# Two float32 matmuls on the identity behind each pair of score matmuls, ahead of an attention loop

## The chip, the cores and the metric

The kernel runs on one core of a Trainium2 chip. The metric is the device time of one execution in microseconds (us), as a median of several runs. The core has five engines with a queue of instructions each: TensorE (PE, with its weight loads shown apart as PEld), VectorE (DVE), ScalarE (ACT), GpSimd (POOL) and SyncE (SP), which here issues most of the DMAs. The engines wait for one another on semaphores. A matmul writes to PSUM, of which there are eight banks of 128 partitions x 512 float32.

## The reference

```python
# x: (4, 512, 256), ctx_1024: (4, 1024, 256); 16 heads of 16
x = x + xattn(layernorm(x), ctx_1024, ctx_1024, Wq, bq, Wo, bo)
x = x + ffn(layernorm(x), wg1, bg1, wg2, bg2, We, be)

# xattn: q, k and v are all projected with the same Wq
qp, kp, vp = (t @ Wq.T + bq for t in (q, k, v))        # split in 16 heads
attn = softmax(qp @ kp.T / sqrt(16))                    # per batch and head, 512 x 1024
out = (attn @ vp) @ Wo.T + bo

# ffn: a router of 20 experts, the two with the largest probability are used
h = gelu(x @ wg1 + bg1)
probs = softmax((h @ wg2 + bg2)[:, :20])
y = sum over e of gate_e * (x @ We_e + be_e)            # gate_e is 0 but for the top two
```

## The kernel before

The work has three parts. `project` turns and projects the tokens of the four batches, and stores queries, keys and values, each as a rounded high part and the rest, in DRAM. `attend_and_feed` computes the attention, and then the experts' layer for the four batches (PE line L1271, VectorE line L1060).

The attention goes over 4 batches x 4 groups of 4 heads. The scores are computed twice. The first time they have the queries on the partitions (`scores`, L1149): an item is a pair of matmuls of 48 rows, one on partitions 0 to 47 and one on 64 to 111, into two of the banks 3 to 6, and VectorE reduces both to maxima (`reduce`, L917). A group has `ITEMS` = 16 items. From the maxima of a group `split_max` (L923 to L931), a transpose on PE (`turn_max`, L1155), a copy by ScalarE (L812) and four small transfers by SyncE (`place_max`, L722) make two more rows of `q_stack`. The second time the scores have the keys on the partitions and those two rows take the maximum off (`keyed`, L1174); ScalarE takes the exponentials (L830), and `weigh` (L1184) multiplies them with the values, in plain float32, four matmuls of 17 weight columns at a time.

In the attention loop a unit is a quarter of a group: eight keyed matmuls in five portions, four items of scores for a later group between them, and two `weigh`, of which one belongs to the unit before. Two items are in flight: PE waits on `scores_read` before it writes an item's banks again.

The change lies ahead of this loop, where PE computes the scores of the first group (16 items) and half of the second (8 items), with `turn_max(1)` ahead of the third of these. Before it, PE waits for the first group's stack (`stack_loaded[0]`) and runs one matmul (L1278). After it, the loop's first keyed matmul waits for `max_placed`, the landing of the first group's maxima:

```python
keyed(unit, g, uu, 0)      # behind: if uu == 0: pe.wait_ge(max_placed, 64 * (NG * b + g + 1))
```

SyncE's queue around it, in order: the loads of the stacks of groups 1 to 3 (L86 queries, L91 keys, L94 values), `bo_row`, the four transfers of `place_max(1, 0)`, the raw weights of the first three pairs of experts (L117), `x_again`, and small constants. The loads of a later batch's stack wait for `out_done` of the loop.

`ident` is a 128 x 128 float32 identity that `project` fills; PE's transposes use it throughout. `KEYED` is bank 0, which `keyed` writes and ScalarE reads from the loop on. `psum[:, KEYED, 0:P]` is 128 of its 512 columns.

Of the kernel before, what the change touches and what calls it, by code (L numbers as in the profile page):

```python
# [13 lines left out]
P = 128  # L14
# [33 lines left out]
def wait(eng, sem, value):  # L48

    if not isinstance(value, int) or value > 0:  # L50
        eng.wait_ge(sem, value)
# [444 lines left out]
def attend_and_feed(nc, psum, ident, wo_t, wg1_t, w_t, q_stack, k_stack, v_stack, stack_loaded, load_stack,  # L496
# [22 lines left out]
    with ExitStack() as ctx:  # L519
# [124 lines left out]
        KEYED, SINGLE, MAXB, OUTB = 0, 2, 3, 7  # L644
        FIRST = ITEMS * 3 // 2

        def scored(i):

            return i // 4 % LT, i // 2 % HP, i % 2
# [493 lines left out]
        def _(pe):  # L1143
            def scores(g, i):

                t, h, half = scored(i)
                for u in range(2):
                    held = slice(u * ROWS, u * ROWS + MROW)
                    last = nc.tensor.matmul(psum[:, MAXB + 2 * (i % 2) + u, :], q_stack[held, g, h, t * P:(t + 1) * P],  # L1149
                                            k_stack[held, g, h, half * 512:(half + 1) * 512], start=True, stop=True)  # L1150
                last.then_inc(scores_done, 1)

            def turn_max(count):
                pe.wait_ge(split_ready, count)
                nc.tensor.transpose(psum[0:2 * GH * LT, SINGLE, 0:P], max_split[:].rearrange(  # L1155
                    "p a u h t -> p (a u h t)").bitcast(F32), ident[:]).then_inc(max_turned, 1)
# [106 lines left out]
            def experts(c, p):  # L1263
# [3 lines left out]
                for t in range(LT):  # L1267

                    wait(pe, expert_in, PER * (PAIRS * c + p - 1) + 4 * (t // 2 + 1))
                    for m, (a, w, k) in enumerate(TERMS):  # L1270
# [8 lines left out]
                             stop=True)  # L1279
            for i in range(ITEMS):  # L1280

                wait(pe, scores_read, i - 1)
                scores(0, i)
            pe.wait_ge(stack_loaded[1], 16 * LOADS)
            for i in range(ITEMS // 2):
                if i == 2:
                    turn_max(1)
                pe.wait_ge(scores_read, ITEMS + i - 1)
                scores(1, i)

            def batch(b, first, last):
                for g in range(NG):
                    for uu in range(UNITS):
# [35 lines left out]
                        if uu == 2 and not (last and g == NG - 1):  # L1329
                            pe.wait_ge(exp_done, 5 * unit + 4)  # L1330
                            turn_max(NG * b + g + 2)
# [75 lines left out]
```

## Time and profile before

| | us |
|---|---|
| median of 3 runs | 740.91 |
| lowest and highest | 740.51, 742.38 |
| profiled execution, its own time | 738.33 |
| span of the profiled execution | 736.5 |
| PE busy in it | 672.0 |
| VectorE busy | 562.6 |
| ScalarE busy | 341.4 |

The profile is of one execution. Its rows give times from the start of the span. PEclk is the clock granted to TensorE, as a share of full speed. Ends of matmuls are modelled, and a few matmul records are missing, so starts are surer than busy sums. A line number is that of the program as it is printed above.

### The profile page before, as it was taken

How to read it: one execution, taken by the hardware profiler on the slowest of the kernel's cores; microseconds unless marked ns; L12 is line 12 of the kernel's file. 1: busy time of each engine (PE TensorE's matmuls, PEld its weight loads, DVE VectorE, ACT ScalarE, POOL GpSimd, SP SyncE). 2: the span in 40 equal slices, each digit the busy share in tenths (PEclk: the TensorE clock that was granted, in tenths of full speed). 3: DMA queues.
4: the chain of work that ended last, by engine and by line, in shares of the span. 5: the costliest groups of instructions: out<-in, count | busy, mean ns of one | idle time of the engine just before them, and what ended most of it. 6: DMA issues, size and time to landing. Idle time of an engine off the chain costs nothing.

```text
span 736.5 us, 11371 instructions
## 1 busy us (share of the span) xinstructions
PE 672.0 (91%) x3649; PEld 392.0 (53%) x3649; DVE 562.6 (76%) x1007; ACT 341.4 (46%) x463; POOL 45.8 (6%) x38
## 2 busy tenths in 40 slices
PE   6878467999999999999999998879999999999997
PEld 5767222333333333333333334268888888888885
DVE  4887695889888989988989883178687677768665
ACT  4554004677777777777877886730400200110000
POOL 2000000000000000000000121123501000000000
PEclk9999655999999999999999999989999999999999
DMA  5998995145553345543345020223100000000000
GB/s 174 323 360 256 302 191 146 30 60 89 87 83 56 58 70 88 87 72 62 55 75 87 8 79 17 65 82 125 58 0 30 0 0 29 1 0 28 1 0 28
DMA packets 51780, 61.99 MB, mean 84 GB/s; under 512 B 14434, under 2 KB 37406, under 8 KB 51742
## 3 DMA queue, kind: packets, MB, share of 16 engines
q1 hardware_dynamic: 45406, 55.21, 32.8%
q10 hardware_dynamic: 6336, 6.29, 2.6%
q8 instruction: 21, 0.34, 0.2%
q14 instruction: 17, 0.14, 0.1%
HBM read 39.86 MB, written 21.23 MB: 83 GB/s over the span
## 4 chain that ended last, share of the span: by engine, by line
PE 63%; ACT 10%; DVE 10%; issue 4%; DMA 1%; SPq 0%; DVEq 0%; ACTq 0%
PE psum L1271 29%; PE psum L1174 11%; PE psum L1184 10%; ACT probs L830 9%; DVE max_part L917 8%; PE psum L1149 5%; PE psum L1211 2%; PE psum L1163 2%; DMA q_stack<-max_rows 1%; PE psum L1229 1%; PE psum L1155 1%; PE psum L1198 1%; ACT o_raw L818 1%; DVE total L1060 1%; PE psum L1221 0%
## 5 line engine op out<-in xcount | busy, mean ns | idle before, releaser
L917 DVE TENSOR_REDUCE max_part<-psum 128x2 f32<-128x1024 f32 x256 | 295.4, 1219 | 49.6 <-PE psum L1149 49.0
L830 ACT ACTIVATE probs<-psum 128x1024 f32<-128x1024 f32 (+1 forms) x320 | 259.1, 851 | 99.8 <-PE psum L1174 92.6
L1060 DVE SCALAR_TENSOR_TENSOR total<-psum,gates,total 128x256 f32<-128x256 f32 x320 | 137.4, 479 | 62.7 <-PE psum L1271 58.3
L1174 PE MATMUL psum<-q_stack,w_t 50*128 50x512 f32 x512 | 148.9, 481 | 17.9 <-ACT probs L830 7.3
L1174 PEld LDWEIGHTS psum<-q_stack,w_t 50*128 50x128 f32 x512 | 60.9, 188 | 155.2 <-ACT probs L830 128.6
L1149 PE MATMUL psum<-w_t,q_stack 48*128 48x512 f32 x512 | 124.5, 463 | 14.3 <-DVE max_part L917 8.5
L1184 PE MATMUL psum<-probs,w_t 128*17 128x512 f32 x1024 | 137.3, 608 | 0.0
L1271 PE MATMUL psum<-w_t,x_t 128*128 (+1 forms) x480 | 113.4, 395 | 0.0
L1271 PE MATMUL psum<-w_t,q_stack 128*128 (+1 forms) x480 | 110.5, 390 | 0.0
L1271 PEld LDWEIGHTS psum<-w_t,x_t 128*128 128x128 f32 x480 | 90.3, 190 | 19.0 <-issue 0.2
L1271 PEld LDWEIGHTS psum<-w_t,q_stack 128*128 128x128 f32 x480 | 89.7, 188 | 18.7 <-DVE total L1060 0.2
L1149 PEld LDWEIGHTS psum<-w_t,q_stack 48*128 48x128 f32 x512 | 64.1, 200 | 53.6 <-DVE max_part L917 50.0
L453 PE MATMUL psum<-tok_t,wq_t 128*128 128x512 f32 x144 | 37.1, 413 | 3.0 <-DVE stage L284 2.3
L1184 PEld LDWEIGHTS psum<-probs,w_t 128*17 128x17 f32 x1024 | 17.0, 95 | 36.5 <-issue 24.6
L453 PEld LDWEIGHTS psum<-tok_t,wq_t 128*128 128x128 f32 x144 | 27.6, 196 | 10.4 <-DVE stage L284 3.0
L685 POOL TENSOR_TENSOR w_t<-w_raw,w_t 128x1024 fp32r<-128x1024 f32 x10 | 23.8, 2391 | 79.2 <-ACT w_t L845 79.2
L877 ACT ACTIVATE q_stack<-psum 84x512 fp32r<-84x512 f32 x4 | 2.4, 594 | 52.6 <-PE psum L1245 52.6
L861 ACT ACTIVATE q_stack<-psum 128x512 fp32r<-128x512 f32 x4 | 2.2, 596 | 41.1 <-PE psum L1221 41.1
L274 DVE TENSOR_TENSOR tok_t<-psum,tok_t 128x512 fp32r<-128x512 f32 x24 | 15.4, 682 | 2.9 <-ACT tok_t L364 2.9
L694 POOL TENSOR_TENSOR be_parts<-be_raw,be_parts 20x256 fp32r<-20x256 f32 x1 | 0.7, 724 | 270.9 <-ACT be_parts L884 270.9
L364 ACT ACTIVATE tok_t<-psum 128x512 fp32r<-128x512 f32 x24 | 13.1, 595 | 9.2 <-PE psum L437 6.4
L812 ACT ACTIVATE max_rows<-psum 32x128 f32<-32x128 f32 x16 | 4.0, 252 | 26.2 <-PE psum L1155 26.2
(109 smaller groups left out, 356.3 us busy)
## 6 DMA issues: line engine op xcount, KB each, us to landing
w_t<-k_parts SPq DMA_DIRECT2D x96, 128.0 KB, 4.7
k_parts<-stage SPq DMA_DIRECT2D x16, 512.0 KB, 7.8
q_stack<-q_parts SPq DMA_DIRECT2D x96, 64.0 KB, 3.9
w_raw<-in_L_ffn_We_dram SPq DMA_DIRECT2D x20, 256.0 KB, 4.8
v_parts<-v_stage SPq DMA_DIRECT2D x8, 544.0 KB, 8.9
w_t<-v_parts SPq DMA_DIRECT2D x16, 272.0 KB, 5.7
c_in<-in_ctx_dram ACTq DMA_DIRECT2D x8, 512.0 KB, 7.0
q_parts<-stage SPq DMA_DIRECT2D x8, 512.0 KB, 9.3
```

Of the source, the lines that this page charges most:

```text
L274: nc.vector.tensor_tensor(tok_t[n][:, LO, k, :], psum[:, TURNED[n] + k, :], tok_t[n][:, HI, k, :].bitcast(F32), ALU.subtract).then_inc(tok ...
L453: last = nc.tensor.matmul(psum[:, PROJ + c, :], wq_t[:, w, k, c * P:(c + 1) * P], tok_t[n][:, a, k, :], start=(m == 0), stop=(m == len(TER ...
L685: nc.gpsimd.tensor_tensor(w_t[:, p, LO], w_raw[:, p % RAW].rearrange("p k i o -> p k (i o)"), w_t[:, p, HI].bitcast(F32), ALU.subtract).th ...
L830: nc.scalar.activation(probs[:, uu % 2, at:at + count, :], psum[:, bank:bank + count, :], ACT.Exp, scale=SCALE).then_inc(exp_done, 1)
L917: nc.vector.tensor_reduce(max_part[:, group % 2, 2 * h:2 * h + 2, t, half:half + 1], psum[:, bank:bank + 2, :], AX_X, ALU.max).then_inc(sc ...
L1060: nc.vector.scalar_tensor_tensor(out=total[:, LT * c + u, :], in0=psum[:, EXPERT + u, e * D:(e + 1) * D], scalar=gates[:, c % 2, u, bass.d ...
L1149: last = nc.tensor.matmul(psum[:, MAXB + 2 * (i % 2) + u, :], q_stack[held, g, h, t * P:(t + 1) * P], k_stack[held, g, h, half * 512:(half ...
L1163: last = nc.tensor.transpose(psum[:, bank, t * P:(t + 1) * P], queries[:, :, t], ident[:])
L1174: last = nc.tensor.matmul(psum[:, KEYED + n - at if count == 2 else SINGLE, :], k_stack[held, g, h, st * P:(st + 1) * P], q_stack[held, g, ...
L1184: last = nc.tensor.matmul(psum[32 * j:32 * j + VW, OUTB, :], v_stack[:, g, st, j * VW:(j + 1) * VW], probs[:, uu % 2, GH * s + j, :], star ...
L1211: last = nc.tensor.matmul(psum[:, (SUMS if c else FIRST_SUMS)[h], u * D:(u + 1) * D], attn_t[:, a, k, t * P:(t + 1) * P], wo_t[:, w, k, :] ...
L1271: last = nc.tensor.matmul(psum[:, EXPERT + t, :], x2_t[c % 2][:, a, k, t * P:(t + 1) * P], w_t[:, bass.ds(p, 1), w, k, :], start=(m == 0), ...
```

## The change

PE runs matmuls of the identity with itself, float32, 128 x 128 x 128, whose result nobody reads: two behind each of the 24 items ahead of the loop, and eight behind the last one.

```diff
+            def keep_warm(times):
+
+                for _ in range(times):
+                    nc.tensor.matmul(psum[:, KEYED, 0:P], ident[:], ident[:], start=True, stop=True)
+
...
 
                 wait(pe, scores_read, i - 1)
                 scores(0, i)
+                keep_warm(2)
             pe.wait_ge(stack_loaded[1], 16 * LOADS)
             for i in range(ITEMS // 2):
                 if i == 2:
                     turn_max(1)
                 pe.wait_ge(scores_read, ITEMS + i - 1)
                 scores(1, i)
+                keep_warm(2)
+            keep_warm(8)
```

## Rows read from the trace of the kernel before

**Rows 1.** The page: granted clock in 40 equal slices of the span, in tenths.
```profile
PEclk9999655999999999999999999989999999999999
```

**Rows 2.** Windows: stretch, length, busy us (instructions) of each engine, clock, DMA share, GB/s.
```profile
core 0: us, PE busy (x) PEld busy (x) DVE busy (x) ACT busy (x) POOL busy (x), PEclk, DMA share, GB/s
52.65:56.05 3.40, 1.28 (x10) 1.24 (x11) 3.23 (x8) 1.70 (x5) 0.00 (x0) 1.00 1.05 402
56.05:59.45 3.40, 3.40 (x10) 2.61 (x9) 2.51 (x6) 0.50 (x2) 0.00 (x0) 0.50 1.01 366
...
76.50:79.95 3.45, 0.00 (x0) 0.00 (x0) 0.90 (x2) 0.03 (x1) 0.00 (x0) 1.00 1.02 232
...
82.50:109.50 27.00, 18.71 (x50) 6.84 (x48) 26.11 (x26) 0.27 (x1) 0.00 (x0) 0.50 1.07 249
109.80:114.60 4.80, 0.00 (x0) 0.00 (x0) 1.38 (x2) 0.00 (x0) 0.43 (x2) 0.50 1.04 265
114.70:131.10 16.40, 16.40 (x62) 6.66 (x63) 10.03 (x12) 8.79 (x11) 0.24 (x3) 0.50 0.30 91
131.20:486.00 354.80, 335.23 (x2097) 128.96 (x2094) 289.75 (x346) 267.58 (x350) 15.94 (x8) 1.00 0.37 64
```

**Rows 3.** Timeline of PE in the part ahead of the loop: start, length, idle before.
```profile
82.06 1.61 PE L1149 MATMUL psum<-w_t,q_stack 48*128 48x512 f32 x4
...
85.70 0.80 PE L1149 MATMUL psum<-w_t,q_stack 48*128 48x512 f32 x2 [0.34 <-DVE max_part L917]
...
108.97 0.80 PE L1149 MATMUL psum<-w_t,q_stack 48*128 48x512 f32 x2 [0.34 <-DVE max_part L917]
```

**Rows 4.** Groups of instructions from 82 to 110 us: count, busy, mean, idle before.
```profile
L917 DVE TENSOR_REDUCE max_part<-psum 128x2 f32<-128x1024 f32 x24 | 27.3, 1217 | 5.9 <-PE psum L1149 5.9
```

**Rows 5.** Timeline from the turned maxima to the loop's first keyed matmul.
```profile
102.70 0.27 ACT L812 ACTIVATE max_rows<-psum 32x128 f32<-32x128 f32 x1 [26.17 <-PE psum L1155]
102.99 2.82 SPq L722 DMA_DIRECT2D q_stack<-max_rows  x4
...
114.68 0.80 PE L1174 MATMUL psum<-q_stack,w_t 50*128 50x512 f32 x2 [4.91 <-DMA q_stack<-max_rows]
```

**Rows 6.** The chain that ended last, in order of time: start, length, what.
```profile
105.18 9.46 DMA q_stack<-max_rows
...
115.48 0.43 PE psum L1149 x2
```

**Rows 7.** Windows cut at the units of the loop: the first three, and two later.
```profile
114.68:121.35 6.67, 6.67 (x24) 2.61 (x24) 4.62 (x4) 4.16 (x5) 0.27 (x3) 0.50 0.73 225
121.35:129.67 8.32, 8.32 (x36) 2.91 (x32) 5.25 (x7) 4.05 (x5) 0.00 (x0) 0.50 0.00 0
129.67:135.75 6.08, 5.86 (x38) 2.37 (x35) 4.65 (x4) 4.17 (x6) 0.00 (x0) 0.88 0.00 0
135.75:141.15 5.40, 5.04 (x36) 1.80 (x32) 4.62 (x4) 4.08 (x6) 0.00 (x0) 1.00 0.01 3
...
147.13:152.54 5.41, 5.06 (x36) 1.80 (x33) 4.69 (x5) 4.05 (x5) 0.00 (x0) 1.00 1.06 128
```

**Rows 8.** Timeline of PE: five bursts of matmuls, one at the low clock.
```profile
127.83 1.91 PE L1184 MATMUL psum<-probs,w_t 128*17 128x512 f32 x8
...
134.76 1.05 PE L1184 MATMUL psum<-probs,w_t 128*17 128x512 f32 x8
...
69.44 1.91 PE L466 MATMUL psum<-ident,k_full 128*128 128x128 f32 x16
72.11 3.07 PE L453 MATMUL psum<-tok_t,wq_t 128*128 128x512 f32 x12 [0.77 <-DVE tok_t L274]
...
478.75 1.06 PE L1237 MATMUL psum<-wg_sb,probs 64*128 64x20 f32 x8
```

**Rows 9.** Timeline of PE around its idle time before 54.77 us.
```profile
50.65 1.91 PE L466 MATMUL psum<-ident,k_full 128*128 128x128 f32 x16
54.77 1.09 PE L437 MATMUL psum<-ident,c_in 128*128 128x128 f32 x8 [2.21 <-DVE tok_t L274]
```

## Prediction

> **What bounds the kernel now.** I read the page's clock row first. PE is at work almost everywhere, and PEclk is at full speed except in three early slices (6, 5, 5 tenths) [rows 1]. The busy time by windows says where [rows 2]: TensorE has its higher level (2.4 GHz, shown as 1.00) until the end of the projections, keeps it for a while after the last matmul (the 512-column projections end at 72.11 + 3.07 = 75.18 us, and 76.5 to 79.95 without a matmul still shows 1.00), and is at the lower level (1.2 GHz, shown as 0.50) in the whole part ahead of the attention loop, in the wait behind it, and in the first 16.4 us of the loop. From 131.2 on it is at full speed. So the question of this change is what those 16.4 us cost and whether the added matmuls give them back.
>
> The part ahead of the loop is not bound by PE. A pair of score matmuls takes 0.80 us at the low clock, and then PE idles 0.34 us for VectorE [rows 3]; the 24 reductions run back to back, 27.3 us, 1.14 us apiece [rows 4]. Behind it comes a wait that is bound by neither: the maxima leave ScalarE at 102.97, SyncE issues their four small transfers from 102.99 on, and PE's first keyed matmul starts at 114.68 after 4.91 us idle [rows 5]. The chain of waits puts 9.46 us of it on the last of these transfers in flight [rows 6]; they hold 4 KB each, and the DMA engines are full from 109.8 to 114.6 (share 1.04) [rows 2], so they stand behind the stacks of the groups 2 and 3, issued earlier. In the loop, the low clock costs much. I cut it by units (from the first keyed matmul of one to that of the next) [rows 7]: 6.67 and 8.32 us for the two that ran at 0.50, 6.08 for the one in which the clock rose, 5.40 and 5.41 for plain units at 1.00.
>
> **The added work, and its price.** `keep_warm` is 24 x 2 + 8 = 56 float32 matmuls of 128 weight columns on 128 moving columns. They wait for nothing and write a bank that nobody has read yet; the first keyed matmul overwrites it in order on PE. VectorE, ScalarE, SyncE and the DMAs get nothing.
>
> No row shows this form, so I bound it. A float32 matmul that is no transpose is two records (eight records for four matmuls of `weigh`, 1.91 us at the low clock and 1.05 at the full one) [rows 8], so the change adds 112 records. Per record at full clock: from below, the 16 transposes on the same identity, 1.91 / 16 = 0.12 us; near it, float32 matmuls with 128 weight columns and only 20 moving, 1.06 / 8 = 0.13; from above, the 512-column ones, 3.07 / 12 = 0.26 [rows 8]. With 128 moving columns ours is nearer the small ones: I take 0.13, and 0.25 at the low clock (the two rows of `weigh` differ by 1.8). Two warming matmuls are then 0.52 us warm, 1.0 us cold.
>
> **Ahead of the loop, cold.** The first pairs still run at 0.50. A pair takes 0.43 us of the chain where matmuls follow one another without a wait [rows 6], so a step of PE is 0.43 + 1.0 = 1.43 us against 1.14 for VectorE: PE sets the pace and each step loses 0.3 us. How many? After the gap before 54.77 dense matmuls brought the clock back at 59.45, 4.7 us after PE had resumed [rows 2, 9]; in the loop it took 16.4 us [rows 2]. With PE now without a gap, I take the former: from 82.06 to about 87, three steps, 0.9 us. At the longer end it is eleven steps and 3.4 us.
>
> **Ahead of the loop, warm.** A step is then 0.25 + 0.52 = about 0.8 us of PE under 1.14 us of VectorE; it is hidden by the reduction before it. Every remaining reduction comes about 0.9 us late, `turn_max` and the four transfers too (issued from 103.9 on). That is still not on the path: they queue behind bytes that were issued before 102 in any case, nothing new is issued in between, and the engines are full until 114.6. So I cost this delay at nothing, with a cover of about 7 us (their issue could slip until what lies ahead of them has drained); without that cover it would cost its 0.9 us.
>
> **The tail.** The last pair starts at 108.97 + 0.9, its own two matmuls end 0.3 + 0.5 later, and `keep_warm(8)` adds 16 x 0.13 = 2.1: PE is done at about 112.8, before 114.68. It has 1.9 us idle before the loop instead of 4.91. Cost on the path 0. In general PE has 114.68 - 82.5 = 32.2 us for 24 pairs (0.3 each warm), the transpose (0.4) and 112 records: it is late only from a record price of 0.22 us, and has eaten the whole gain below at 0.27.
>
> Here the Trainium skill speaks against the change: the page "TensorE: Matmul & The Clock Gate", section "Part 3: Packing small matmuls", says that a weight load overlaps matmuls in flight only where their row groups differ. Here all use the full rows. By that, load and stream would add, an estimate of 0.2 us or a little over for a record, and PE would be done just before 114.68: still nothing lost, and no gap left. The 16 transposes in 1.91 us with weight loads on the same rows don't look like it.
>
> **The loop at full clock.** Units 1 and 2 become 5.4 us each. Unit 0 has no `weigh` of a unit before it (1.05 us at full clock), and in a full unit part of that is hidden by the exponentials (4.05 us of ScalarE): between 4.4 and 5.4, I take 4.8. The sum is 6.67 + 8.32 + 6.08 = 21.1 before, 4.8 + 5.4 + 5.4 = 15.6 after: 5.4 us gained (4.8 to 6.0). Nothing behind takes it back: SyncE's loads for the next batch wait on the loop's own `out_done`, and the maxima of the next group go out over idle DMA queues (share 0.00 in unit 2) [rows 7].
>
> The profiled execution takes 738.33 us (span 736.5 and 1.8 around it), 2.6 less than the median of the runs, 740.91. Sum: 738.33 - 5.4 = 732.9; moved to the median, 735.5. A longer cold stretch in the timed runs could be behind these 2.6 us (a cold microsecond of the loop costs about 0.3); the gain would then be up to 8, and the time 733.
>
> **The open point: does the clock hold through 1.9 us?** Two rows pull apart. After 75.18 it held for 4.8 us without any matmul [rows 2, 8]. But PE's idle time from 50.65 + 1.91 = 52.56 to 54.77, 2.21 us, was followed by a fall at 56.05, 1.3 us after PE had resumed with transposes [rows 2, 9]. Our gap is slightly shorter and has dense matmuls before it and fully busy PE behind it. With so little between the two rows it may hold in one run and fall in another.
>
> The same page, section "Part 4: PE-mode transpose", says that transposes don't count as busy in the way matmuls do. By that the gap before 56.05 was in effect well over 3 us, since transposes stood on both sides, and is no precedent for 1.9 us between matmuls; by the bare row it is one. It moves my chance of holding from one half to 0.6. No row here separates the two.
>
> **Rivals.** (A) Forecast: the clock rises in the score part and holds: 735.5. For: the cold loop units; the cover of the DMA wait. (B) It rises, but falls in or just behind the gap. The loop starts cold at 114.68 as now and needs its 16 us again: no gain, 740.9 (739.5 to 742). For it the 2.21 us row. (C) Other sign: the clock stays low through the score part, because pairs on 48 rows with small matmuls between them don't raise it (it did not rise in 27 us of pairs alone, nor in 16 us of the loop). PE then needs 24 x 0.43 + 112 x 0.25 + 0.4 = 38.7 us from 82.5: 121.2, 6.5 us late, and the loop is still cold: 747.4. A record price over 0.27 at full clock ends on the same side. Against: a step has PE without a gap, which raised it within 4.7 us at 59.45. (D) The clock rises late, about 98: the score part ends 3.4 us late, PE is done at 115.3, the loop starts 0.6 late but warm: 736.1, with A's sign.
>
> **How the numbers follow.** A 0.56, D 0.06, B 0.24, C 0.14 (with the dear record in it). A measurement of this kernel tells about 0.3% (2.2 us) from no change. Faster by more: A and D and a little of B, 0.63. Within: 0.23. Slower: 0.14. A's own range is 732.5 to 737 (gain 4 to 8). For 8 in 10 the range must take in B: 732.5 to 742.
>
> **What would show it.** In the profile after: 224 more PE records, half weight loads (two records a matmul); PEclk at 1.00 from about 87; steps of 1.4 us before, 1.14 after; `keep_warm` records 0.13 apart; PE idle 2 us before the first keyed matmul, which still starts near 114.7 on the maxima's transfer; PEclk 1.00 there; units of 4.8, 5.4, 5.4. Wrong would be: a 0.50 again in the gap (B); PEclk 0.50 through the score part, and PE and not a DMA as what the loop's start follows (C); a loop start that moves by the 0.9 us (the cover was thinner).

## The result, and the profile after

The change makes the kernel a little slower, by 1.2%: 749.16 us median of 6 runs (747.8 to 752.29) against 740.9 (740.51 to 742.38), a ratio of 1.0117 with a 95% interval of 1.009 to 1.0143. The forecast was 735.5. The profiled execution took 748.27 us (span 746.5).

The granted clock by slices and the group of the new matmuls, from the page of the kernel after (count, busy, mean ns, idle before):

```profile
PEclk9999655999999999999999999999999999999999
L1156 PE MATMUL psum<-ident 128*128 128x128 f32 x112 | 32.1, 447 | 0.0
```

The low slices are still there, as in [rows 1]. Windows of the kernel after, cut where the clock changes and at the loop's units (columns as in [rows 2]):

```profile
82.50:126.90 44.40, 44.38 (x142) 28.38 (x142) 28.73 (x26) 0.27 (x1) 0.78 (x4) 0.50 0.91 206
126.90:130.90 4.00, 4.00 (x24) 3.84 (x22) 1.23 (x1) 0.00 (x0) 0.00 (x0) 0.60 0.50 154
130.88:135.92 5.04, 4.08 (x25) 1.59 (x24) 4.27 (x4) 4.05 (x5) 0.00 (x0) 1.00 0.00 0
135.92:141.36 5.44, 5.06 (x32) 1.87 (x33) 4.97 (x6) 4.05 (x5) 0.00 (x0) 1.00 0.00 0
141.36:146.76 5.40, 5.25 (x33) 1.92 (x33) 5.15 (x7) 4.16 (x6) 0.00 (x0) 1.00 0.00 0
```

Two things are to be seen. In the score part (the 24 items ahead of the loop) PE is busy for all of 44.40 us, and the clock is 0.50 all the time; it rises only at 130.1, in the run of matmuls behind the last pair. And the loop then runs at full clock from its first unit: 5.04, 5.44 and 5.40 us against 6.67, 8.32 and 6.08 in [rows 7]. The timeline of PE and SyncE shows what it cost to get there (as [rows 3] and [rows 5]):

```profile
100.50 1.22 PE L1156 MATMUL psum<-ident 128*128 128x128 f32 x4
101.65 0.79 PE L1149 MATMUL psum<-w_t,q_stack 48*128 48x512 f32 x2
102.37 1.22 PE L1156 MATMUL psum<-ident 128*128 128x128 f32 x4
...
117.25 2.82 SPq L722 DMA_DIRECT2D q_stack<-max_rows  x4
...
126.94 4.01 PE L1156 MATMUL psum<-ident 128*128 128x128 f32 x20
130.88 0.50 PE L1179 MATMUL psum<-q_stack,w_t 50*128 50x512 f32 x2
```

A step (a pair of score matmuls and the identity matmuls behind it) is 102.37 - 100.50 = 1.87 us, where it was 1.13. The transfers of the maxima are issued at 117.25, not at 102.99. The loop starts at 130.88, behind the last identity matmul and without a wait for a DMA. The chain that ended last says the same; where [rows 6] had the transfer, it now has only PE:

```profile
102.44 1.15 PE psum L1156 x4
103.59 0.72 PE psum L1149
```

The sum of the two profiled executions: the loop starts 130.88 - 114.68 = 16.2 us later (24 steps of 0.74 more are 17.8, the last eight matmuls 3.9, less the 4.9 of waiting that they fill; 0.6 us remains over). Its first three units give 21.07 - 15.88 = 5.2 back. The rest of the span is 1.0 us shorter. Of this 0.9 us lies between 491 and 532 us of the kernel before, where a low stretch near the start of the experts' layer lasts 6.8 us in the kernel before and 3.4 in this one. 16.2 - 5.2 - 1.0 = 10.0, the difference of the spans.

### The profile page after: what moved, and what is told of

Same layout as the page of the kernel before. It is cut to its first block, busy times and chain, and to the rows that moved or that the text cites. A ratio compares the mean times of both kernels' runs of the same rounds, so it can differ in the third digit from the quotient of the medians.

```text
span 746.5 us, 11595 instructions
## 1 busy us (share of the span) xinstructions
PE 692.8 (93%) x3761; PEld 413.5 (55%) x3761; DVE 564.5 (76%) x1007; ACT 341.3 (46%) x463; POOL 45.9 (6%) x38
## 4 chain that ended last, share of the span: by engine, by line
PE 67%; ACT 11%; DVE 7%; issue 4%; DVEq 0%; ACTq 0%
PE psum L1276 29%; PE psum L1179 11%; ACT probs L830 10%; PE psum L1189 9%; PE psum L1149 7%; DVE max_part L917 6%; PE psum L1156 4%; PE psum L1216 2%; PE psum L1168 1%; PE psum L1234 1%; PE psum L1203 1%; ACT o_raw L818 1%; PE psum L1160 1%; DVE total L1060 0%; PE psum L1226 0%
## 5 line engine op out<-in xcount | busy, mean ns | idle before, releaser
L1179 PE MATMUL psum<-q_stack,w_t 50*128 50x512 f32 x512 | 145.8, 471 | 13.6 <-ACT probs L830 7.8
L1189 PE MATMUL psum<-probs,w_t 128*17 128x512 f32 x1024 | 134.7, 598 | 0.0
L1149 PE MATMUL psum<-w_t,q_stack 48*128 48x512 f32 x512 | 121.7, 454 | 6.7 <-DVE max_part L917 0.6
L1149 PEld LDWEIGHTS psum<-w_t,q_stack 48*128 48x128 f32 x512 | 61.9, 195 | 40.3 <-DVE max_part L917 32.8
L1156 PE MATMUL psum<-ident 128*128 128x128 f32 x112 | 32.1, 447 | 0.0
L1156 PEld LDWEIGHTS psum<-ident 128*128 128x128 f32 x112 | 25.1, 317 | 10.7 <-issue 10.7
```

The costliest lines, as they stand in the source:

```text
L1156: nc.tensor.matmul(psum[:, KEYED, 0:P], ident[:], ident[:], start=True, stop=True)
L1179: last = nc.tensor.matmul(psum[:, KEYED + n - at if count == 2 else SINGLE, :], k_stack[held, g, h, st * P:(st + 1) * P], q_stack[held, g, ...
L1189: last = nc.tensor.matmul(psum[32 * j:32 * j + VW, OUTB, :], v_stack[:, g, st, j * VW:(j + 1) * VW], probs[:, uu % 2, GH * s + j, :], star ...
```

## The experiments

The kernel before was timed again beside each of four groups of them, with medians of 739.3, 740.0, 739.7 and 739.7 us and single runs from 734.7 to 744.1; each kernel below is compared with the runs of the kernel before from its own group. The change itself was timed only for the result, beside 740.9. Where the times of a kernel fall in two kinds, its runs are listed in place of a ratio. A single run says little about the time, since the runs of the kernel before spread over 9 us; its profile is what is read. None of the kernels below was faster than the kernel before by more than the noise.

**One run of eight, none in the steps.** `keep_warm(8)` behind the last pair, and no other.

```diff
                 scores(1, i)
+            keep_warm(8)
```

> Only the eight matmuls behind the last pair stay, at the place where PE idles 4.9 us for the maxima's transfer. Theory 1 (the clock follows what PE does; a run of identity matmuls alone raises it, a step of a pair and two of them does not): the score part keeps its 1.14 us a step, the run takes 16 x 0.24 = 3.9 us inside the wait, the clock rises at its end or within some us of the loop, units of 4.8 to 5.4 us in place of 6.7 and 8.3: up to 5 us faster, 736 to 740. Theory 2 (once fallen at 80 us, the clock stays low for 51.2 us whatever PE does, since both traces show this length): the clock rises at 131 as before and the time is 741.

738.21 us beside 739.32, ratio 0.9997 (0.997 to 1.0023): no difference. Its windows, cut at the clock's changes:

```profile
109.66:113.60 3.94, 3.78 (x18) 3.48 (x16) 1.49 (x2) 0.00 (x0) 0.00 (x0) 0.50 1.03 182
113.70:117.00 3.30, 1.09 (x7) 0.68 (x7) 0.31 (x1) 0.55 (x1) 0.78 (x4) 1.00 1.11 332
117.10:123.80 6.70, 6.29 (x25) 2.67 (x24) 4.65 (x5) 4.27 (x6) 0.00 (x0) 0.50 0.54 162
```

Theory 2, a fixed time at the low clock, falls here: the clock rose after 34 us, right at the end of the run. It fell again 1.2 us after the loop had started (at 115.91, after 2.47 us idle). The first three units take 17.8 us, between the 21.07 of the kernel before and the 15.88 of the change, and the loop starts 1.2 us later than before.

**One run of twelve ahead of the first pair.**

```diff
+            keep_warm(12)
             for i in range(ITEMS):
```

> Twelve identity matmuls in one run ahead of the first pair, nothing else. Cold they take 24 x 0.24 = 5.8 us on the path of the score part. Theory 1: the clock rises at about 86 to 89 us, and then falls again in the score part, in which PE works 0.5 us of each 1.14. Theory 2: it stays at 0.50 to about 131. The time is of less interest: the wait for the maxima's transfer hides most of the 5 us.

736.55 us in one run. The windows: the run, what follows, and the rest of the score part:

```profile
82.30:88.10 5.80, 5.80 (x27) 5.53 (x28) 0.00 (x0) 0.00 (x0) 0.00 (x0) 0.50 1.07 394
88.20:91.50 3.30, 1.48 (x8) 0.42 (x6) 3.01 (x3) 0.00 (x0) 0.00 (x0) 1.00 1.10 278
91.70:114.90 23.20, 16.16 (x41) 5.88 (x41) 23.10 (x24) 0.27 (x1) 0.15 (x1) 0.50 1.06 200
```

As theory 1 had it: the clock is up by 88.2, when the run has ended, and falls again at 91.6 with pairs alone. The maxima are issued at 108.19, 5 us late, and the loop starts at 114.92, right behind the last pair and not waiting for them: their delay costs nothing, the cover of the prediction is real.

**The idle time before the score part filled.** 24 matmuls of the same form at the end of the projections, into bank 0; alone, and with the change.

```diff
             projections(B - 1, 2)
+            for _ in range(24):
+                nc.tensor.matmul(psum[:, 0, 0:P], ident[:], ident[:], start=True, stop=True)
```

> 24 identity matmuls at the end of the projections, where PE then idles 6.9 us until the score part: 48 records of 0.12 to 0.14 us at full clock, 5.8 to 6.7 us, all inside the idle time. Nothing in the score part. Theory 1: the clock does not fall at 80 us; the score part then has PE at work half of each 1.14 us step, so that it may fall there later; the loop starts at 114.7, cold or warm: 736 to 741. Theory 2: no fall at 80, so no 51.2 us either; if it falls later, it stays low 51.2 us from there and the loop is cold for longer: 741 to 748.

> The whole change, and ahead of it the 24 identity matmuls at the end of the projections, so that the score part is entered at full clock. If the price of the change is the low clock alone, a step is 0.8 to 1.0 us of PE under VectorE's 1.14, the score part is not longer than before, and the loop starts near 114.7 at full clock with units of 5.0, 5.4, 5.4 us: 735 to 736. If two matmuls a step are dear even at full clock (over 0.22 us a record), PE paces the score part and the time is over 741.

Alone: 741.92 beside 739.32, ratio 1.0038 (1.0013 to 1.0063), a little slower. The clock falls at 85.7 instead of 80. In its profile the last transfer of the maxima landed 14.14 us after its issue, against 9.46 in [rows 6], and the loop started at 119.88; whether the added matmuls had a part in that was not tried. With the change: four runs, 746.86, 737.14, 749.43 and 748.66 us. PE still idled 2.7 us at the end of the bridge in the profile of it, and the clock fell at 81.0. The run of 737.14 has a mean granted clock of 0.983, the others 0.960 to 0.964. So the same program has two kinds of times, some 11 us apart, and the mean granted clock tells them apart. The profile is of the slower kind, with the score part at 0.50; that the run of 737.14 had it at full clock is inferred from its mean.

**A longer bridge.** 30 matmuls instead of 24, with the change; and the same with 20 instead of 8 behind the last pair.

```diff
+            for _ in range(30):
...
+            keep_warm(20)      # in the second of them; 8 in the first
```

> The change with 30 identity matmuls (60 records of 0.115 us, 6.9 us) at the end of the projections, so that PE's idle time before the score part is closed where 24 left 2.7 us. Reading so far: the clock rises only when PE does dense full-row matmuls, a step of a pair and two identity matmuls does not raise it, but may be enough to hold it. Then this kernel enters the score part at full clock, keeps it, steps are VectorE's 1.14 us, and the loop starts at 115 us: 734 to 737, with some runs that lose the clock in the gap of 2 to 3 us ahead of the loop. Rival: two matmuls a step don't hold it either; it falls a few us into the score part, steps are 1.87 us again and the time is that of the change, 748.

> As the one before, with 20 instead of 8 matmuls behind the last pair (40 records of 0.115 us, 4.6 us), so that PE has no idle time left ahead of the loop either. If the clock is held by work alone: full clock from the projections on, loop from 115 at full clock in every run, 734 to 735, less spread than with 8. If the maxima's transfer lands before PE is through with them, up to 1 us is lost. Rival as before: 748 and more if two matmuls a step don't hold the clock.

Medians 744.78 and 751.75 beside 740.01. The first: six runs of 738.11 to 742.55 with a mean clock of 0.976 to 0.987, six of 747.01 to 753.21 with 0.958 to 0.964. The second: four of 740.2 to 743.81 (0.978 to 0.988), eight of 750.09 to 756.31 (0.956 to 0.967). The profile of the first is of its better kind, and shows the price of the steps at full clock. Its windows and two steps of its timeline:

```profile
82.10:111.40 29.30, 28.73 (x162) 18.82 (x162) 27.79 (x27) 0.27 (x1) 0.00 (x0) 1.00 1.07 230
114.20:127.70 13.50, 10.14 (x39) 3.90 (x39) 6.83 (x6) 5.67 (x7) 0.77 (x4) 0.50 0.63 185
```

```profile
82.70 0.71 PE L1158 MATMUL psum<-ident 128*128 128x128 f32 x4
83.34 0.50 PE L1151 MATMUL psum<-w_t,q_stack 48*128 48x512 f32 x2
83.77 0.71 PE L1158 MATMUL psum<-ident 128*128 128x128 f32 x4
```

PE needs 83.77 - 82.70 = 1.07 us a step, just under VectorE's 1.13, so that the part is as long as before. But even here the loop starts cold, at 117.56 after 6.13 us idle, and nothing is gained. In the profile of the second, the clock fell at 85.4 and the steps were 1.87 us again. This is no case of steps of two that lose the clock without a gap: the bridge was not closed in it. The 60 records ended at 81.0, and PE idled 2.90 us before the score part, where the profile of the first has 0.30:

```profile
83.93 0.47 PE L1285 MATMUL psum<-q_stack 48*128 48x512 f32 x1 [2.90 <-PEq L133]
```

Whether such a gap is what parts the two kinds of times in the other runs can't be seen, since each kernel has one profile.

**How much does a step need?** Four behind each pair; three behind each pair; and four behind every second pair, which are as many as in the change, in the same queue, only placed otherwise. The last has one run of its own and a second set of 12.

```diff
-                keep_warm(2)
+                keep_warm(4)            # first kernel; 3 in the second
...
+                if i % 2:               # third and fourth kernel, in both loops
+                    keep_warm(4)
```

> The change with four identity matmuls behind each pair instead of two. Cold, a step is 0.72 + 2 x 1.15 = 3.0 us. If it is the share of dense full-row matmuls in PE's time that decides (61% with two, 76% with four), the clock rises within some us of 82, after one or two steps, and the rest has steps of 0.3 + 0.9 = 1.2 to 1.4 us: the loop starts near 116 to 120 at full clock, 736 to 741. If four in a row between pairs don't raise it either, 24 steps of 3.0 us make it 768 and more.

> The change with three identity matmuls behind each pair. Cold a step is 0.72 + 3 x 0.5 = 2.3 us, at full clock 0.24 + 3 x 0.27 = 1.1 to 1.25 us. If the amount per step decides and three is enough: rise within 10 us, loop at 117 to 121 at full clock, 737 to 741. If three is still too little: 24 x 2.3 = 55 us, loop at 142, 757.

> As many identity matmuls as the change, but four behind every second pair and none behind the others. If the mean share of dense matmuls over several us decides, nothing changes: no rise in the score part, 748. If the length of an uninterrupted run of them decides (four make 2.2 us here), the clock rises in the score part and the time falls to 736 to 742.

> Four identity matmuls behind every second pair, the earlier kernel, timed. If bunching decides, the clock rises early or late in the score part in nearly all runs: 736 to 744, median near 740, no run near 748. If its one look was luck, most runs are at 746 to 750 like the change.

742.98, 755.42 and 737.18 us in one run each, and 738.41 beside 739.7 for the timed one (ratio 0.9988, 0.9961 to 1.0015). The score part of the one with four, from its profile:

```profile
82.50:87.70 5.20, 5.20 (x19) 3.89 (x20) 2.45 (x2) 0.00 (x0) 0.00 (x0) 0.50 1.07 391
87.80:123.30 35.50, 35.50 (x240) 27.33 (x239) 27.41 (x25) 0.27 (x1) 0.78 (x4) 1.00 0.96 208
```

and of the one with three:

```profile
83.60:127.50 43.90, 43.90 (x154) 30.97 (x152) 23.84 (x22) 0.27 (x1) 0.78 (x4) 0.50 0.79 169
127.60:135.80 8.20, 8.20 (x57) 6.38 (x56) 6.13 (x5) 0.00 (x0) 0.00 (x0) 1.00 0.67 208
```

The kernel with four behind every second pair has two profiles, the single run and then the timed set:

```profile
82.90:106.20 23.30, 23.30 (x90) 16.53 (x88) 17.26 (x15) 0.00 (x0) 0.00 (x0) 0.50 1.06 239
82.90:91.80 8.90, 8.50 (x32) 6.07 (x33) 5.67 (x5) 0.00 (x0) 0.00 (x0) 0.50 1.08 387
```

With four in a row the clock rises 5.2 us into the score part; with three it rises only after 44 us, in the twentieth step, with PE busy without a gap in both (one profile each). With four behind every second pair it rose after 24 us in the one profile and after 9 us in the other, and none of the 13 runs (736.87 to 743.45) is near the times of the change, 747.8 to 752.29. These 56 matmuls raised the clock earlier than the 80 of the kernel with three behind each pair, and up to the rise PE was busy without a gap in the single run with 56 as in the one with 80: here neither their number nor PE's busy share tells a rise from none, but their placing does. How soon it comes is not settled by the placing, as 9 and 24 us for the same kernel show. Nor is the loop's start: in the profile of the timed set PE waits 4.67 us for the maxima's transfer, the clock falls in this gap at 119.2, and the first three units take 20.95 us, as long as before.

**A run ahead of the change's own steps.** `keep_warm(12)` ahead of the first pair and then the change as it is.

> The change with a run of 12 identity matmuls ahead of the first pair. The run takes 5.5 us and raises the clock at about 88 us, as it did alone. If steps with two hold it: 1.13 us a step to 114.2, eight more to 116.5, no or little gap, loop from 116.5 to 118 at full clock: 736 to 738 in nearly every run. If they hold it in some runs only: two groups of times, 737 and 752. If never: 753.

738.16 us beside 739.7, ratio 0.9986 (0.9959 to 1.0013), all 12 runs from 735.55 to 742.28 with mean clocks of 0.978 to 0.988. It does more work than the change and is some 10 us faster than it, when each is compared with the kernel before of its own group (1.5 us less, and 8.3 us more). From its profile: the run, the score part, the loop's start, and a new fall.

```profile
82.20:85.90 3.70, 3.70 (x18) 3.70 (x18) 0.00 (x0) 0.00 (x0) 0.00 (x0) 0.50 1.06 395
86.10:115.90 29.80, 29.23 (x169) 19.43 (x167) 27.79 (x27) 0.27 (x1) 0.78 (x4) 1.00 1.07 231
116.00:120.10 4.10, 3.28 (x20) 1.52 (x24) 3.39 (x3) 3.23 (x5) 0.00 (x0) 1.00 0.80 240
120.20:126.90 6.70, 6.70 (x30) 2.46 (x22) 3.94 (x4) 3.11 (x4) 0.00 (x0) 0.50 0.00 0
```

Steps of two hold a clock that is up. The gain stays away for another reason: the loop's first keyed matmul comes at 115.93 without a gap, and the clock falls 4 us into the loop all the same. The first three units take 18.26 us, against 21.07 before and 15.88 in the change.

**Longer runs in the wait.** No matmuls in the steps, 20 or 14 behind the last pair.

> No identity matmuls in the score part, 20 behind the last pair. Score part as in the kernel before (1.13 us a step), then from 109.7 us 16 records at 0.24 us until the clock rises at about 113.5, and 24 at 0.115 us: PE is busy until 116.3. The maxima's transfer has landed between 114.6 and 119.9 us in the profiles so far. The loop starts at 116.3 or with the landing, at full clock: up to 1.7 us late, 5.2 us gained in the units, so 3 to 5 us faster than before where the clock holds. Rival: it is lost again in what is left of the gap, as with eight, where the profile shows it rise at 113.6 and fall at 117.1: then no more than 1 us.

> As the one before with 14: PE is busy until about 115. Never late for the transfer, but up to 5 us idle where that lands late. If late landings are common the clock is lost in some runs, and the median lies between those with 8 (738.2 beside 739.3) and with 20; if not, it is the best of the three, 735.

740.14 both, beside 739.73 (ratios 0.9992, 0.9969 to 1.0015, and 0.999, 0.9963 to 1.0017). The rival came true: in both profiles the clock rises at 112.3 to 112.7 and falls at 119.1 to 119.5, two microseconds into the loop (which with 14 starts after 2.83 us idle). With 20 the gap ahead of the loop is short:

```profile
117.14 0.50 PE L1179 MATMUL psum<-q_stack,w_t 50*128 50x512 f32 x2 [1.45 <-DMA q_stack<-max_rows]
```

The clock is low again from 119.2 to 132.7, and the first three units take 20.4 us, almost the 21.07 of the kernel before.

**Which steps cost.** Two behind each of the first 16 pairs only, and behind each of the last eight only, without the eight at the end.

> Two identity matmuls behind each of the first 16 pairs only, nothing behind the last eight. Low clock throughout: 16 steps of 1.87 us, the maxima leave ScalarE 12 to 14 us late (115 to 117), their transfer then finds emptier queues and lands some 3 us after its issue; the last eight steps at 1.13 us end at about 122 and cover it. The loop starts at 121 to 123, cold: 747 to 750. If the wait for the transfer still hid 7 us of the delay, as the prediction had it, and took 10 us from the issue otherwise, the loop would start at 129 or later: 755.

> Two identity matmuls behind each of the last eight pairs only. The maxima leave on time (103 us), the last eight steps take 1.87 in place of 1.13 us, 5.9 us in all, and the last two matmuls 1.15: PE is through at 117, about 2 us after the transfer lands at its usual time. The loop starts at 117, cold: 740 to 744.

743.11 and 741.28 us, one run each, both cold in the score part. The second is as expected: PE is through at 115.96, and the loop starts at 117.42 with the landing of the transfer. The first is a miss for the time: the maxima are issued at 114.60, and the loop starts at 121.09 right behind the last pairs, 6.4 us late; but the loop is cold for 8.0 us only, not 16.4. Also, 3.7 us after the end of the last issue at 117.4 the transfer has landed: late issue, short flight. The whole delay of 12 us by the first 16 steps costs 6.4 because the last eight steps and the queue's backlog lie beside it. The loop's start is in the expected range; what the expectation had wrong is how long the loop stays cold.

## Why the prediction was wrong

The step that failed is "Ahead of the loop, cold", in the words "With PE now without a gap, I take the former: from 82.06 to about 87, three steps". A PE without a gap was taken for the cause of a rise. But what ran ahead of the rise at 59.45 was, behind eight records of transposes, a run of 512-column matmuls and nothing between them, as the timeline of the kernel before shows:

```profile
55.62 4.59 PE L453 MATMUL psum<-tok_t,wq_t 128*128 128x512 f32 x12
```

The loop's 16.4 us, also without a gap and also of pairs with other matmuls between them, was the nearer row. Measured: no rise in 24 steps, 44.4 us. So the term "three steps, 0.9 us" of the sum became 24 steps of 0.74 us, and the loop started at 130.88 and not at 114.68.

Rival C, at 0.14, is what happened in the score part: the clock low throughout, and PE as what the loop's start follows. That its time, 747.4, is so near the measured 749.16 is luck. It had the loop start at 121.2, and it was 130.88, 9.7 us later; and it had the loop cold, where it was warm from its first unit, which gave 5.2 us back.

Point by point:

- Price of a record: 0.25 us at the low clock was taken; four in a step take 1.15, or 0.29 each, and in a long run 0.23 (5.49 us for 24). At full clock 0.13 was taken; 0.16 in a step, 0.115 in a run of 60. The near rows were good.
- Price of the pair beside them: 0.43 us at the low clock and 0.25 at the full one were taken from the loop, where pairs follow pairs; measured 0.72 and 0.43. That is the larger part of the missed size of C (1.87 us a step instead of 1.43).
- The cover of the maxima's transfer: right. 5 us of delay cost nothing with the run of twelve ahead. In the change the delay was 14 us, more than the cover of 7, but PE was later still, so that it did not decide.
- The loop's units at full clock: right, 15.88 us in all against 15.6.
- The open point, whether the clock holds into the loop: judged by the gap, which is not all. It fell 1.2 to 4 us into the loop behind idle times of 2.47, 2.83 and 1.45 us and behind none. It held in the profiles of the change, of four per pair and of the single run with four behind every second pair, where there was no gap either. What tells these apart is open; the start of the loop at full clock is itself light in both (PE busy 3.28 us of 4.10 with the run of twelve, 4.08 of 5.04 in the change).
- Here the page "TensorE: Matmul & The Clock Gate" of the Trainium skill, section "Part 1: The HAM clock gate", says that activity of the array releases the throttle. With busy time as the measure of activity, the trace disagrees: 44 us at 100% busy and 0.50.

The prediction raised its chance of holding to 0.6 by the reading that transposes do not count in the way matmuls do, and found no row that separates the two readings. The kernel before has one that bears on it, at its start:

```profile
9.91 1.90 PE L437 MATMUL psum<-ident,c_in 128*128 128x128 f32 x8
11.74 2.56 PE L453 MATMUL psum<-tok_t,wq_t 128*128 128x512 f32 x10
```

Eight transposes take 1.90 us here and 1.09 at 54.77 [rows 9], so they ran at the low clock (the first record of the clock in this trace, full speed, is at 11.67). The next matmuls, at 0.26 us each, ran at full speed, and PE had done nothing but 24 transposes since 4.42. Transposes alone stood ahead of a rise, so that reading was weak support.

With the clock up from the first step, as in the kernel with the run of twelve, the change is neither faster nor slower than before. So its loss is the low clock in the score part: 24 steps that PE paces at 1.87 us. Why steps of two do not raise the clock is not shown.

## What to carry to other kernels

Matmuls added to keep the clock up have two prices, and at the low clock they cost about twice: where the clock is low when they begin and they don't raise it, they pace the part they were meant to help. Ask of each filler whether it can raise the clock and not only hold it, and look for a row of the same arrangement; PE's busy share did not tell it here. Count what the full clock is worth at most (here 5.2 us) before paying for it. A run long enough to raise the clock, put where PE waits anyway, cost almost nothing here, but it gained nothing clear of noise either, as the clock fell again just behind the loop's start.

## What the runs showed of the hardware

- Whether the clock rises in the score part depends on how the identity matmuls are placed: 0 of 6 runs of the change have a mean clock above 0.960, and of the 12 timed with as many matmuls in fours 11 have 0.971 to 0.985 and one 0.964. That it is the length of a run that counts was not shown apart from other readings (fewer switches between pairs on 48 rows and full-row matmuls, for one).
- Eight profiles of different kernels, this one and the one before among them, show a rise between 127.6 and 131.2 us, in different work; a fixed time is excluded by the others (86, 88, 92, 106, 112 and 114 us), but why so many fall there is open. The rise of the change itself (130.1) and that with three behind each pair (127.6) are among the eight, so that the identity matmuls raised the clock in these two is not shown.
- Steps of two held the clock for 29.3 and 29.8 us in the two profiles in which it was up and no gap of over 0.3 us stood ahead of them, but did not raise it in 44: what holds the clock need not raise it.
- The last of the four 4 KB transfers of the maxima landed 9.5 to 14.1 us after its issue in profiles in which it was issued at 105 to 106 us. None of these kernels changes a DMA or SyncE's queue; what sets the flight time was not tried. It differs by up to 4.7 us between these profiles, and may be a part of the 9 us by which single runs of the kernel before differ.
